# One transfer per context chunk, alternated batch products, and row maxima one tile ahead in a fused attention and expert kernel

## The diff under test

Columns and rows of a chunk come in one transfer of 512 KB, with a semaphore for each two chunks of a half. The transfers of tiles 0 and 1 are all issued at the start; those of tile j from 2 on wait for the sums of tile j-2. The second half of `w_qkv` is issued behind the transfers of the last tile. TensorE alternates the halves product by product, does chunk 0 of the scores of tile j+1 ahead of `attend(j)` and chunks 1 to 3 behind it. VectorE takes the maxima of tile j+1 before it reads out tile j, and makes `mneg`, `selb` and `selw` behind the first layer norm instead of ahead of it. GpSimd issues its first transfers ahead of the causal mask.

```diff
-            def load_chunks(eng, j, half, part):
+            def load_chunks(eng, j, half):
+                if j >= 2:
+                    eng.wait_ge(pv_done, j - 1)
                 for c in range(FEW):
                     n = (HB * j + half) * NCH + c
                     r = eng.value_load(order[0:1, n:n + 1], min_val=0, max_val=BC - 1)
-                    eng.dma_start(cbuf[j % 2][:, half, c, part * D:(part + 1) * D],
-                                  ctx_both[bass.ds(r, 1), :, part * D:(part + 1) * D].rearrange("a p n -> p (a n)")
-                                  ).then_inc((ld_rows if part else ld_cols)[j % 2][half], 16)
+                    eng.dma_start(cbuf[j % 2][:, half, c], ctx_both[bass.ds(r, 1)].rearrange("a p n -> p (a n)")
+                                  ).then_inc(ld_pair[j % 2][half][c // 2], 16)
+
+            def wait_chunk(eng, j, c):
+                if c % 2 == 0:
+                    for half in range(HB):
+                        eng.wait_ge(ld_pair[j % 2][half][c // 2], 32 * (j // 2 + 1))
 # SyncE
+                    sp.wait_ge(order_ready, 2)
+                    load_chunks(sp, 0, 0)
+                    load_chunks(sp, 1, 0)
                     counts = load_counts(sp)
-                    load_chunks(sp, 0, 0, 0)
-                    for j in range(NT):
-                        if j + 1 < NT:
-                            if j >= 1:
-                                sp.wait_ge(scores_done, HB * j)
-                            load_chunks(sp, j + 1, 0, 0)
-                        if j >= 2:
-                            sp.wait_ge(pv_done, j - 1)
-                        load_chunks(sp, j, 0, 1)
-                        if j:
-                            load_further(sp, counts, j - 1)
-                    sp.wait_ge(scores_done, HB * NT)
-                    sp.dma_start(wqkv_sb[:, KD // 2:KD], w_qkv[:, KD // 2:KD]).then_inc(ld_w, 16)
-                    load_further(sp, counts, NT - 1)
+                    for j in range(NT):
+                        load_further(sp, counts, j)
+                        if j + 2 < NT:
+                            load_chunks(sp, j + 2, 0)
+                        if j + 3 == NT:
+                            sp.dma_start(wqkv_sb[:, KD // 2:KD], w_qkv[:, KD // 2:KD]).then_inc(ld_w, 16)
 # GpSimd: load_chunks(pool, 0, 1) and (pool, 1, 1) ahead of the causal mask, (pool, 2, 1) and (pool, 3, 1) behind it
 # VectorE
-                    nc.vector.tensor_scalar(mneg[:], mrow[:], -1.0, DROPPED, ALU.add, ALU.mult
-                                            ).then_inc(kept_copies, 1)
...
                     vec.wait_ge(ld_x, 16 * NT)
                     for j in range(NT):
                         norm_stats(j)
                     norm_tiles(vec, 0)
+                    # mneg, selb and selw are made here, each then_inc(selw_ready, 1)
...
+                    maxima(0)
+                    for j in range(NT):
+                        if j + 1 < NT:
+                            maxima(j + 1)
+                        readout(j)
 # TensorE
-                    def scores(j):
-                        if j >= 2:
+                    def scores(j, chunks):
+                        if j >= 2 and chunks[0] == 0:
                             pe.wait_ge(exp_ready, j - 1)
-                        for half in range(HB):
-                            pe.wait_ge(ld_cols[j % 2][half], 16 * FEW * (j // 2 + 1))
-                            for c in range(FEW):
-                                ins = chunk_scores(bank[half * S:(half + 1) * S, j % 2, c * P:(c + 1) * P],
-                                                   j, half, c, cbuf[j % 2][:, half, c])
-                            ins.then_inc(scores_done, 1)
+                        for c in chunks:
+                            wait_chunk(pe, j, c)
+                            for k in range(KD):
+                                for half in range(HB):
+                                    b = HB * j + half
+                                    nc.tensor.matmul(bank[half * S:(half + 1) * S, j % 2, c * P:(c + 1) * P],
+                                                     xT[:, k, b * S:(b + 1) * S],
+                                                     cbuf[j % 2][:, half, c, k * P:(k + 1) * P],
+                                                     start=(k == 0), stop=False)
+                            for half in range(HB):
+                                ins = nc.tensor.matmul(bank[half * S:(half + 1) * S, j % 2, c * P:(c + 1) * P],
+                                                       chosen(HB * j + half, c), mneg[:], start=False, stop=True)
+                                if c == FEW - 1:
+                                    ins.then_inc(scores_done, 1)
...
-                        for half in range(HB):
-                            for c in range(1, FEW):
+                        for c in range(1, FEW):
+                            for half in range(HB):
                                 ins = sum_chunk(j, half, probT[:, j % 2, c], cbuf[j % 2][:, half, c, D:2 * D],
                                                 False, c == FEW - 1)
                         ins.then_inc(pv_done, 1)
 
-                    scores(0)
+                    scores(0, range(FEW))
                     for j in range(NT):
                         further_scores(j)
                         if j + 1 < NT:
-                            scores(j + 1)
+                            scores(j + 1, (0,))
                         attend(j)
+                        if j + 1 < NT:
+                            scores(j + 1, range(1, FEW))
```

More of the change, by code:

```diff
@@ L189, in build_program @@
             ld_w, ld_wf = sem("ld_w"), sem("ld_wf")
-            ld_cols = [[semp(f"ld_cols{b}_{half}") for half in range(HB)] for b in range(2)]
-            ld_rows = [[semp(f"ld_rows{b}_{half}") for half in range(HB)] for b in range(2)]
+            ld_pair = [[[semp(f"ld_pair{b}_{half}_{c}") for c in range(FEW // 2)] for half in range(HB)] for b in range(2)]
             ident_ready, zeroed = semp("ident_ready"), semp("zeroed")
@@ L275, in _ @@
                                             base=0, pattern=[[-1, P]], channel_multiplier=1).then_inc(ident_ready, 1)
+                    pool.wait_ge(order_ready, 2)
+                    load_chunks(pool, 0, 1)
+                    load_chunks(pool, 1, 1)
                     for half in range(HB):
@@ L284, in _ @@
                                                 channel_multiplier=1).then_inc(causal_ready, 1)
-                    pool.wait_ge(order_ready, 2)
-                    load_chunks(pool, 0, 1, 0)
-                    for j in range(NT):
[L289 to L292, removed]
-                        if j >= 2:
-                            pool.wait_ge(pv_done, j - 1)
-                        load_chunks(pool, j, 1, 1)
+                    for j in range(2, NT):
+                        load_chunks(pool, j, 1)
                 @block.scalar
@@ L359, in _ @@
                                             ).then_inc(order_ready, 1)
-                    nc.vector.tensor_copy(selb[:], sel[:]).then_inc(selw_ready, 1)
-                    nc.vector.tensor_copy(selw[:], sel[:].rearrange("r (b c) -> r b c", b=B)[:, :, 0:FEW].unsqueeze(3)
-                                          .broadcast_to([BC, B, FEW, S])).then_inc(selw_ready, 1)
                     vec.wait_ge(ld_x, 16 * NT)
@@ L366, in _, with maxima @@
                     norm_tiles(vec, 0)
+                    nc.vector.tensor_scalar(mneg[:], mrow[:], -1.0, DROPPED, ALU.add, ALU.mult
+                                            ).then_inc(selw_ready, 1)
+                    nc.vector.tensor_copy(selb[:], sel[:]).then_inc(selw_ready, 1)
+                    nc.vector.tensor_copy(selw[:], sel[:].rearrange("r (b c) -> r b c", b=B)[:, :, 0:FEW].unsqueeze(3)
+                                          .broadcast_to([BC, B, FEW, S])).then_inc(selw_ready, 1)
                     counts = load_counts(vec)
                     vec.wait_ge(order_ready, 3)
-                    for j in range(NT):
+                    def maxima(j):
                         b = j % 2
@@ L383, in _, with readout @@
                                                 ALU.mult).then_inc(nmax_ready, 1)
+                    def readout(j):
                         vec.wait_ge(exp_ready, j + 1)
@@ L406, in _ @@
                     pe.wait_ge(sel_ready, 1)
-                    pe.wait_ge(kept_copies, 2)
+                    pe.wait_ge(kept_copies, 1)
                     nc.tensor.matmul(bank[0:1, 4, 0:BC], k_row, sel[:], start=True, stop=True)
@@ L416, in _, with chosen @@
                     pe.wait_ge(xT_ready, NT)
-                    pe.wait_ge(selw_ready, 2)
+                    pe.wait_ge(selw_ready, 3)
+                    def chosen(b, c):
+                        return (selw[:, b, c] if c < FEW
+                                else selb[:, b * NCH + c:b * NCH + c + 1].broadcast_to([BC, S]))
```

(19 more changed lines are left out.)

## What the kernel has to compute

```python
x = x + _L0_xattn_ref(_layernorm(x), ctx_2048, mask_BxS2_bk0)   # first block
x = x + _L0_attn_ref(_layernorm(x), w_qkv, w_out)               # causal self attention, 16 heads
x = x + _L0_ffn_ref(_layernorm(x), router_w, ...)               # 64 experts, top 8, and a shared one

def _L0_xattn_ref(hidden_states, memory_tokens, memory_mask):
    scale = 1.0 / sqrt(D)
    scores = einsum('bsd,bmd->bsm', hidden_states, memory_tokens) * scale
    scores = where(memory_mask[:, None, :], scores, -1e30)
    attn = softmax(scores, axis=-1)
    readout = einsum('bsm,bmd->bsd', attn, memory_tokens)
    valid_b = any(memory_mask, axis=-1)
    return where(valid_b[:, None, None], readout, 0)
```

## The kernel as it stood

| What | Before |
|---|---|
| Time, median of 3 runs (lowest to highest) | 470.56 us (470.25 to 472.91) |
| Time of the profiled execution | 469.77 us |
| Its span in the trace | 468.1 us |
| PE, DVE, ACT, POOL busy, share of the span | 84%, 55%, 35%, 33% |
| Last readout of the first block (L395) begins | 84.55 us |
| Moved from 0 to 100 us | 26.51 MB, 265 GB/s on average |

### Profiler output for the unedited kernel

How to read it: one execution, slowest core, us unless ns; L and a number is a source line. 1 busy time by engine, 2 the same in 40 slices (tenths; PEclk the granted TensorE clock), 3 DMA queues, 4 the chain that set the end, 5 groups by cost and what they waited for, 6 DMA issues and landing times. The chain is left out here.

```text
span 468.1 us, 9632 instructions
## 1 busy us (share of the span) xinstructions
PE 391.2 (84%) x2982; PEld 304.5 (65%) x2983; DVE 259.2 (55%) x848; ACT 166.0 (35%) x325; POOL 155.6 (33%) x181
## 2 busy tenths in 40 slices
PE   1589886699968995929999999998999999994575
PEld 1477572344437843519978989897999899993222
DVE  5211022310049636676777868686777778751397
ACT  1210111301133403504555656564556656662000
POOL 5424110000000002013555656565765656653000
PEclk9899997899986597966999999999999999998699
DMA  7989863599642001001999989898999952321794
GB/s 242 332 296 359 279 200 123 206 421 416 158 192 81 3 0 64 27 12 49 303 316 316 329 308 317 310 319 290 323 307 320 319 190 75 86 80 50 267 387 156
DMA packets 34001, 103.30 MB, mean 221 GB/s; under 512 B 8302, under 2 KB 8534, under 8 KB 33434
## 3 DMA queue, kind: packets, MB, share of 16 engines
q1 hardware_dynamic: 20986, 77.41, 46.7%
q0 software_dynamic: 12960, 25.20, 16.3%
HBM read 97.56 MB, written 17.01 MB: 245 GB/s over the span
## 5 line engine op out<-in xcount | busy, mean ns | idle before, releaser
L1086 PE MATMUL bank<-slotT,places 128*128 128x112 f32 x1008 | 128.9, 282 | 1.2 <-ACT slotT L1197 0.5
L1086 PEld LDWEIGHTS bank<-slotT,places 128*128 128x128 f32 x1008 | 119.4, 194 | 2.4 <-issue 0.8
L1048 POOL DMA_INDIRECT gathered<-tokens,idx x65 | 65.3, 1004 | 90.8 <-DVE idx L1044 88.1
L1053 POOL DMA_INDIRECT rows<-eo,idx x65 | 64.8, 997 | 27.5 <-issue 23.7
L1031 DVE TENSOR_SCALAR pick<-slot_no,jtab,gpos 128x112 bf16<-128x112 bf16 x260 | 62.2, 306 | 0.4 <-PEq L766 0.3
L1191 ACT ACTIVATE eo<-bank,wslot 112x512 f32<-112x512 f32 x65 | 44.7, 687 | 26.8 <-PE bank L1093 26.8
L1150 DVE TENSOR_TENSOR hid<-sil,bank 128x112 f32<-128x112 f32 x65 | 17.6, 271 | 51.2 <-ACT sil L1186 51.2
L1160 DVE TENSOR_TENSOR dn_lo<-places,dn_hi 128x512 fp32r<-128x512 f32 x63 | 44.1, 700 | 0.0
L1197 ACT ACTIVATE slotT<-bank 128x448 f32<-128x448 f32 x65 | 34.9, 536 | 17.9 <-PE bank L1065 17.9
L1065 PEld LDWEIGHTS bank<-ident,gathered 112*128 112x128 f32 x260 | 30.5, 144 | 15.8 <-DMA gathered<-tokens,idx 8.7
L1065 PE MATMUL bank<-ident,gathered 112*128 112x112 f32 x260 | 37.5, 267 | 3.6 <-DMA gathered<-tokens,idx 3.5
(11 more groups left out here) (191 smaller groups left out, 543.7 us busy)
## 6 DMA issues: line engine op xcount, KB each, us to landing
places<-in_w_expert SPq DMA_DIRECT2D x63, 768.0 KB, 7.7
places<-rows SPq DMA_DIRECT2D x8, 1024.0 KB, 12.3
cbuf<-in_ctx_both POOLq DMA_DIRECT2D x16, 256.0 KB, 5.2
cbuf<-in_ctx_both SPq DMA_DIRECT2D x16, 256.0 KB, 5.3
places<-in_ctx_both POOLq DMA_DIRECT2D x16, 256.0 KB, 5.8
places<-in_ctx_both SPq DMA_DIRECT2D x16, 256.0 KB, 5.5
places<-in_w_qkv SPq DMA_DIRECT2D x2, 1536.0 KB, 8.4
last<-in_w_expert SPq DMA_DIRECT2D x2, 768.0 KB, 21.7
```

Source lines behind the costliest of these rows:

```text
L1048: return nc.gpsimd.indirect_dma_start(gathered[0:slots, b], None, tokens, bass.IndirectOffsetOnAxis(ap=idx[0:slots, u, 0:1], axis=0), boun ...
L1053: return nc.gpsimd.indirect_dma_start(rows, bass.IndirectOffsetOnAxis(ap=idx[0:slots, u, 1:2], axis=0), eo[0:slots, b], None, bounds_check ...
L1086: ins = nc.tensor.matmul(bank[:, 2 + b, half * SL:(half + 1) * SL], gate_w(w, half, k), slotT[:, b, k], start=(k == 0), stop=(k == KD - 1))
```

## On the chip

The edit cost 1.9% of the run time.

| What | Before | After |
|---|---|---|
| Time, median (lowest to highest) | 470.4 us (467.46 to 472.91), 4 runs | 480.2 us (475.69 to 481.63), 4 runs |
| Ratio to before | | 1.019, 95% interval 1.010 to 1.029 |
| Span of the profiled execution | 468.1 us | 477.8 us |
| Time of the profiled execution | 469.77 us | 479.4 us |
| Last readout of the first block begins | 84.55 us | 95.55 us |

A forecast was written before the change was run, and what follows sets the result against it. TensorE and the chunk transfers were taken to bound the first block, transfers after the change; 2.4 to 8.4 us from earlier scores plus 7.4 to 10.7 us in the tail gave 10 to 19, taken as 15.5: 455.0 us, range 448.5 to 462.0.

The forecast's parts named there:

- The block sets the end: First block: everything behind it waits for its last readout, at 84.55 us before, so its gain should pass to the end.
- The alternated halves run side by side: TensorE, first block: with halves overlapping, a tile's sums take about 3.4 us, its scores 4 to 5 us instead of 7.8.
- Transfers bound the block at about 10.5 us a tile: First block: transfers set the pace, tiles 2 and 3 released by sums of tiles 0 and 1 at about 34 and 44 us.
- The clock: Tail of the first block: last sums take 6.66 us at a low clock before, 3.4 to 6.7 us after the change.
- The tail: First block, last scores to last readout: 7.4 to 10.7 us instead of 18.1 us, saving 7.4 to 10.7 us.
- The strongest way to a slower kernel: First block: loads wait for whole sums; at some 200 GB/s a tile needs 21 us, time about 475 us.
- the 58 to 64 us of the prediction: First block: last scores end at about 58 us, or 64 if scores don't overlap, against 66.4 us before.

## Looking back

### Why the prediction was wrong

The main cause: transfers and products of the first block wait for each other in a ring. TensorE takes chunk 0 of tile j+1 ahead of the sums of tile j; the combined transfer of tile j+1 is issued only when the sums of tile j-1 have freed its buffer; so the sums of a tile, ready to run, wait for a transfer that could only be started late. A turn took 20.4 us: 9.5 us from the issue to the first chunk, 3.8 us of scores, turning and copying, 6.3 us of sums, and 0.8 us to the next issue. Before, the sums started 13.4, 14.0 and 10.1 us apart, because columns were released by the scores of the tile two before, earlier than the sums. The number that shows it: with the sums of a tile put ahead of all scores of the next, and nothing else touched, the kernel took 468.4 us instead of 480.2 us. With columns and rows transferred apart again as before, and the rest of the change kept, it took 469.4 us. With the combined transfers alone put into the kernel before, where four chunks of scores stand in the ring instead of one, it took 496.2 us, and the sums started 25.5 and 27.5 us apart.

Point by point:

- The block sets the end, and what happens in it passes on: right. Its last readout came 11.0 us later and the span grew by 9.7 us.
- The alternated halves run side by side: right. 16 records of the scores took 1.04 us after, where 8 took 1.04 us before. At the full clock the scores of a tile took 3.7 us and its sums 3.65 us (the latter in the kernels that had such a tile; in the changed kernel they took 5.1 to 6.4 us); 4 to 5 and 3.4 us were said. Done alone on the kernel before, this brought the time from 470.0 to 464.8 us. The Trainium skill, "TensorEngine Tiling (Array Packing)", Key Properties, has that different tiles can load weights and multiply in parallel; the trace agrees by the pace above.
- "Transfers bound the block at about 10.5 us a tile, those of tiles 2 and 3 released by the sums of tiles 0 and 1 at about 34 and 44 us": this is the step that failed. They were issued at 43.9 and 64.3 us. The release by the sums was seen, but not that the sums of tile 1 stand on TensorE behind chunk 0 of tile 2; the reckoning let loads and products run beside each other where they could only take turns. From 35 to 45 us 3 and 7 GB/s moved. The ring explains the 20.4 us between the two releases, where 10 us were said. That the first release already came 10 us late is another matter: chunk 0 of tile 1 began only at 33.05 us, behind 4.34 us of "issue" (idle time for which the profile shows no cause), and then the sums of tile 0 took 6.22 us at a low clock instead of 3.4 us. How the 10 us split up beyond that was not worked out.
- The prediction had no term for the first chunks of a tile, only the 10.5 us of all its bytes. The first products started 9.5 us after the issue of a tile whose 4.2 MB took about 12 us in all, so half of the bytes, those of chunks 0 and 1, were complete only after four fifths of the time.
- The clock was counted only in the tail. From 50 to 60 us it was granted at 0.50 of full speed, the lower of its two levels, 1.2 instead of 2.4 GHz: after 7.57 us without a product the next 16 records took 1.98 us instead of 1.04 us, and the sums 6.26 us instead of 3.65 us. So this idle wait cost its length and over 3 us behind it.
- The tail, 7.4 to 10.7 us from the last scores to the last readout: right, 8.8 us against 18.1 us. It was gained, and lost again in the ring: the last scores ended at 86.7 us instead of the 58 to 64 us of the prediction.
- The strongest way to a slower kernel was named as slow queues, 200 GB/s and 475 us. It was the same dependence on whole sums, but the queues moved 346 to 409 GB/s when they ran, and stood still between. That its 475 us lies near the 480.2 us measured is luck.

What stays open: the ring explains the loss against the kernel before, not why neither of the two kernels without it (the sums put first, or the transfers apart again) came down to the 464.8 us of the alternated halves alone. They took 468.4 and 469.4 us. Both show two pauses of 4.5 to 5.8 us on "issue" (the alternated halves alone had one of 4.3 us and shorter ones), and three of the four sums took 5.1 to 6.1 us at a low clock (one of four with the alternated halves alone). How much each costs wasn't separated. What moving the maxima ahead brings by itself wasn't run either; that the 8.8 us tail comes from it, and not from the order of the sums, is argued.

### What to carry to other kernels

Before buffers are released later or a transfer is made larger, write down for every queue what stands ahead of what, and look for a ring: if a product on an in-order engine waits for a transfer, and that transfer waits for a product queued behind an earlier such wait, two buffers act as one. Work whose inputs are here goes ahead of work whose inputs are still to be fetched. When an engine is sped up, time its waits too, since here the first products behind each wait of over 7 us ran at half the pace (1.98 us instead of 1.04 us). And change one thing at a time: the alternated halves alone were 1.3% faster, the whole change 1.9% slower.

### What the runs showed of the hardware

- Float32 products of 64 columns of weights each, alternated between the two halves of a tile, ran at twice the pace of the same products done one half after the other: 16 records in 1.04 us against 8.
- A pause of 4.3 to 5.8 us on "issue" stood behind skipped blocks of code while transfers ran at about 400 GB/s (4.3 us in the changed kernel, 4.5 and 5.8 us with the sums first). With these blocks and their branches taken out of the program it was gone from the first block; in its place stood waits of 2.54 us for transfers, and of 3.20 and 1.79 us for the exponential. The Trainium skill, "Runtime: NRT & Kernel Launch", Instruction fetch mechanics, says that a taken branch to a target outside the window of loaded instructions forces a fetch by DMA before execution can go on. The pauses' place and their going agree with that; the fetch itself was not singled out by a row.
- Taking out code that never runs made the program slower: 489.4 us instead of 480.2 us for the changed kernel, 475.2 instead of 468.4 us with the sums first. All of it lay behind the first block: from its last readout to the end 397.8 us instead of 382.3 us, and 393.4 instead of 383.6 us, in the profiled executions. In the unedited expert loop of the first of them VectorE stood still 5.5 us once, 3.9 us of it with its input ready, and 3.0 us on "issue". Why pauses came up there was not tested.
